# Self-attention projections: chunk order, a ring of four part buffers, merged stores, interleaved value tiles and earlier stack loads

**Profiler page.** One profiled execution on the slowest core, in us unless ns is written; L12 is line 12 of the kernel. 1 busy time (PEld: TensorE's weight loads), 2 busy tenths in 40 slices (PEclk: granted clock), 3 DMA queues, 4 the chain that ended last, 5 costly groups with the idle time before them and its releaser, 6 DMA issues. The chain is left out here.

```text
span 2695.9 us, 39760 instructions
## 1 busy us (share of the span) xinstructions
PE 2071.8 (77%) x11896; PEld 1540.7 (57%) x11897; DVE 1170.9 (43%) x2758; ACT 900.2 (33%) x1852; POOL 447.6 (17%) x363
## 2 busy tenths in 40 slices
PE   6689979255999997228999634999999971993398
PEld 5476847122232223217899532898898861683397
DVE  6856730835777773232333333222222214673122
ACT  2403421124777774002333210333333320440021
POOL 0100000001000000061222103445435520000422
PEclk9799989677999999558999865999999995995699
DMA  4002110022111110731212271222222211008111
GB/s 133 0 16 94 57 34 0 18 82 80 46 46 37 40 31 9 249 107 29 34 33 34 48 246 65 59 45 53 56 45 49 46 27 55 1 1 282 57 32 27
DMA packets 135158, 161.93 MB, mean 60 GB/s; under 512 B 25994, under 2 KB 114835, under 8 KB 135029
## 3 DMA queue, kind: packets, MB, share of 16 engines
q1 hardware_dynamic: 106709, 127.47, 14.8%
q0 software_dynamic: 28032, 32.60, 6.7%
q10 hardware_dynamic: 288, 0.39, 0.1%
HBM read 113.47 MB, written 58.82 MB: 64 GB/s over the span
## 5 line engine op out<-in xcount | busy, mean ns | idle before, releaser
L1454 PE MATMUL banks<-m_rowsT,x_normT 128*128 128x128 f32 x4032 | 486.6, 280 | 28.6 <-DVE m_rowsT L1516 14.7
L1454 PEld LDWEIGHTS banks<-m_rowsT,x_normT 128*128 128x128 f32 x4032 | 472.3, 195 | 58.7 <-issue 49.4
L1464 PE MATMUL banks<-e_w,m_hT 128*128 x2016 | 456.3, 379 | 2.5 <-ACT m_y L1549 2.5
L1464 PEld LDWEIGHTS banks<-e_w,m_hT 128*128 128x128 f32 x2016 | 373.2, 190 | 49.2 <-issue 3.7
L1539 ACT ACTIVATE m_hT<-banks,m_bias 128x128 f32<-128x128 f32 x848 | 241.7, 368 | 383.4 <-PE banks L1454 383.4
L1962 ACT ACTIVATE sh_pT<-banks 128x1024 f32<-128x1024 f32 x256 | 250.8, 1024 | 27.1 <-PE banks L1921 27.1
L1411 POOL DMA_INDIRECT scratch_acc<-m_y,m_ids x106 | 173.0, 1632 | 514.8 <-ACT m_y L1549 465.0
L1520 DVE COPY m_ids<-m_rows 128x1 int32<-128x1 int32 x126 | 19.3, 153 | 503.2 <-POOLq L1417 503.2
L1501 DVE TENSOR_SCALAR x_normT<-e_w 128x2048 f32 x129 | 159.4, 1236 | 147.6 <-PEq L1470 92.1
L1006 POOL DMA_INDIRECT scratch_rows<-x_norm,r_place x176 | 189.9, 1079 | 131.3 <-issue 53.0
L1986 DVE TENSOR_REDUCE sh_mhalf<-banks 128x1 f32<-128x512 f32 x308 | 194.2, 682 | 36.5 <-PE banks L1870 36.5
(11 more groups left out here) (324 smaller groups left out, 2647.3 us busy)
## 6 DMA issues: line engine op xcount, KB each, us to landing
e_w<-L_W SPq DMA_DIRECT2D x32, 1024.0 KB, 12.3
m_rows<-scratch_rows SPq DMA_DIRECT2D x126, 132.5 KB, 2.1
e_w<-L1f_W SPq DMA_DIRECT2D x16, 1024.0 KB, 12.0
a_bt<-bias SPq DMA_DIRECT2D x16, 616.0 KB, 3.8
scratch_parts<-sp_part SPq DMA_DIRECT2D x48, 128.0 KB, 1.9
sh_ks<-scratch_parts SPq DMA_DIRECT2D x96, 64.0 KB, 2.2
sh_qs<-scratch_parts SPq DMA_DIRECT2D x90, 64.0 KB, 2.3
scratch_acc<-x_resid SPq DMA_DIRECT2D x2, 2048.0 KB, 9.2
```

The lines of the kernel that those rows point to most:

```text
L1454: mm = pe.matmul(ps[:, H_BANK + f // 4, f % 4 * P:(f % 4 + 1) * P], w1_tile[:, u, k, f * P:(f + 1) * P], rowsT[:, u, k, :], start=(k == 0) ...
L1464: mm = pe.matmul(ps[:, Y_BANK, 0:D], hT[:, u, f, :], w2_sb[:, bass.ds(e, 1), f, :], start=(f == 0), stop=(f == FB - 1))
```

**Old kernel.**

| | us |
|---|---|
| median of 3 runs (2717.55 to 2722.61) | 2717.78 |
| the profiled execution's own time | 2697.85 |
| its span | 2695.9 |
| first projection matmul starts | 534.36 |
| first matmul of the attention stage starts | 643.5 |
| TensorE busy, of the span | 2071.8 (77%) |
| VectorE busy, of the span | 1170.9 (43%) |
| ScalarE busy, of the span | 900.2 (33%) |

**Reference program.**

```python
h = _layernorm(x, ln1_g, ln1_b)
qkv = h @ w_qkv + b_qkv
q, k, v = jnp.split(qkv, 3, axis=-1)          # each reshaped to (B, S, 16, 16)
scores = jnp.einsum('bshd,bthd->bhst', q, k) / np.sqrt(16)
attn = jax.nn.softmax(scores, axis=-1)
o = jnp.einsum('bhst,bthd->bshd', attn, v).reshape(B, S, D)
x = x + o @ w_o + b_o
```

**Patch.** The part buffers of the query and key chunks become one ring of four, with the three parts side by side, and one transfer of 384 KB stores all three parts of a chunk. The chunks go by batch and by group of 128 channels, keys ahead of queries, so that the first four chunks hold all that the first four steps of the attention read. Each chunk's matmuls are followed by those of one value tile, and VectorE adds the value bias of a tile between the chunks' operations. The key differences are formed once in each four chunks. The stack buffers are allocated outside the two stages; the 54 loads of the first three steps' stacks are issued in the projection stage from the seventh chunk on, five after each chunk's store, on the queue of the stores, and the stage's end waits for them. The ones rows of the stacks are set in the projection stage too, and the loads that ScalarE's queue issued are gone.

```diff
+        U = 4
+        sb_ = lambda n, shape, dt=F32: ctx.enter_context(nc.sbuf_tensor(f"sh_{n}", shape, dt))
+        qs = [sb_(f"qs{u}", [SR + PARTS, 2, SEQ], BF16) for u in range(U)]
+        ks = [sb_(f"ks{u}", [SR + PARTS, 2, SEQ], BF16) for u in range(U)]
+        kd = [sb_(f"kd{u}", [SR, 2, CH], BF16) for u in range(U)]
+        def stack_loads(s):
+            b, hp, u = s // (HEADS // 2), s % (HEADS // 2), s % U
+            channels = slice(hp * 2 * DK, (hp + 1) * 2 * DK)
+            loads = []
+            for j, (i, k) in enumerate(PROD):
+                at = slice(j * DK, (j + 1) * DK)
+                loads += [(kd[u][at, :, :], parts_d[k, channels, b * CH:(b + 1) * CH].rearrange("(h p) n -> p h n", p=DK)),
+                          (qs[u][at, :, :], parts[0, i, channels, b * SEQ:(b + 1) * SEQ].rearrange("(h p) n -> p h n", p=DK)),
+                          (ks[u][at, :, :], parts[1, k, channels, b * SEQ:(b + 1) * SEQ].rearrange("(h p) n -> p h n", p=DK))]
+            return loads
...
+            NQ, R = 4 * NCH, 4
+            chunks = [(j, 2 * b + c) for b in range(BATCH) for g in range(2) for j in (2 + g, g) for c in range(2)]
+            is_key = [j >= 2 for j, _ in chunks]
...
+            part, part_d = sb2("part", [P, R, PARTS, CH], BF16), sb2("part_d", [P, 2, PARTS, CH], BF16)
...
             @block.sync
             def _(sp):
                 w.wait(sp)
+                def store(n):
+                    j, c = chunks[n]
+                    sp.wait_ge(split, n + 1)
+                    sp.dma_start(parts[j // 2, :, (j % 2) * P:(j % 2 + 1) * P, c * CH:(c + 1) * CH].rearrange("i p n -> p i n"),
+                                 part[:, n % R, :, :]).then_inc(stored[n % R], 16)
                 def store_steps(m):
-                    j, b = 2 + m // 2, m % 2
+                    b, g = m // 2, m % 2
                     sp.wait_ge(d_split, m + 1)
-                    for i in range(PARTS):
-                        sp.dma_start(parts_d[i, (j % 2) * P:(j % 2 + 1) * P, b * CH:(b + 1) * CH], part_d[i][:, m % 2, :]).then_inc(d_stored[m % 2], 16)
+                    sp.dma_start(parts_d[:, g * P:(g + 1) * P, b * CH:(b + 1) * CH].rearrange("i p n -> p i n"),
+                                 part_d[:, m % 2, :, :]).then_inc(d_stored[m % 2], 16)
+                loads = [load for s in range(U - 1) for load in stack_loads(s)]
                 for n in range(NQ):
-                    j, c = n // NCH, n % NCH
-                    sp.wait_ge(split, n + 1)
-                    for i in range(PARTS):
-                        sp.dma_start(parts[j // 2, i, (j % 2) * P:(j % 2 + 1) * P, c * CH:(c + 1) * CH], part[i][:, n % 2, :]).then_inc(stored[n % 2], 16)
-                    if n >= K0 + 3 and n % 2:
-                        store_steps((n - K0 - 3) // 2)
+                    store(n)
+                    if n % 4 == 0 and n:
+                        store_steps(n // 4 - 1)
+                    if n == 6:
+                        for u in range(R):
+                            sp.wait_ge(stored[u], 16)
+                        sp.wait_ge(d_stored[0], 16)
+                    if n >= 6:
+                        for to, from_ in loads[(n - 6) * 5:(n - 5) * 5]:
+                            sp.dma_start(to, from_).then_inc(stacked, 16)
                 store_steps(3)
+                for to, from_ in loads[(NQ - 6) * 5:]:
+                    sp.dma_start(to, from_).then_inc(stacked, 16)
+                for u in range(R):
+                    sp.wait_ge(stored[u], NQ // R * 16)
                 for u in range(2):
-                    sp.wait_ge(stored[u], NQ // 2 * 48)
-                    sp.wait_ge(d_stored[u], 2 * 48)
+                    sp.wait_ge(d_stored[u], 2 * 16)
+                sp.wait_ge(stacked, 16 * len(loads))
             @block.tensor
             def _(pe):
                 w.wait(pe)
-                for n in range(NQ):
-                    j, c = n // NCH, n % NCH
+                def chunk(n):
+                    j, c = chunks[n]
                     if n >= 4:
                         pe.wait_ge(rest_done, n - 3)
-                    if n >= K0 + 4:
-                        pe.wait_ge(k_sb, n - K0 - 3)
+                        if is_key[n - 4]:
+                            pe.wait_ge(k_sb, sum(is_key[:n - 3]))
                     for k in range(KD):
                         mm = pe.matmul(ps[:, n % 4, :], wqkv[:, k, j * P:(j + 1) * P], core.xnT[:, k, c * CH:(c + 1) * CH],
                                        start=(k == 0), stop=(k == KD - 1))
                     mm.then_inc(mm_done, 1)
-                for t in range(NT):
+                def values(t):
                     if t >= 4:
                         pe.wait_ge(v_sb, t - 3)
                     for k in range(KD):
...
                                        start=(k == 0), stop=(k == KD - 1))
                     mm.then_inc(v_mm, 1)
+                for n in range(NQ):
+                    chunk(n)
+                    values(n)
             @block.gpsimd
             def _(pool):
                 pool.memset(vh[:, :, :, DK:DK + 1], 1.0).then_inc(ones, 1)
+                pool.wait_ge(ones, 1)
+                for u in range(U):
+                    pool.memset(ks[u][SR:SR + PARTS, :, :], 1.0).then_inc(ones_in, 1)
             @block.scalar
                 def high(n):
-                    j, u = n // NCH, n % 2
                     act.wait_ge(mm_done, n + 1)
-                    if n >= 2:
-                        act.wait_ge(stored[u], 48 * (n // 2))
-                    act.activation(part[0][:, u, :], ps[:, n % 4, :], ACT.Identity, bias=bqk[:, j:j + 1]).then_inc(high_done, 1)
+                    if n >= R:
+                        act.wait_ge(stored[n % R], 16 * (n // R))
+                    act.activation(part[:, n % R, 0, :], ps[:, n % 4, :], ACT.Identity, bias=bqk[:, chunks[n][0]:chunks[n][0] + 1]).then_inc(high_done, 1)
...
                 for n in range(NQ):
                     high(n)
-                    if n >= K0:
+                    if is_key[n]:
                         keys(n)
                     if n:
                         middle(n - 1)
-                    if n >= K0 + 2 and n % 2 == 0:
-                        step_high((n - K0 - 2) // 2)
-                    if n >= K0 + 3 and n % 2:
-                        step_middle((n - K0 - 3) // 2)
+                    if n % 4 == 2:
+                        step_high(n // 4)
+                    if n % 4 == 0 and n:
+                        step_middle(n // 4 - 1)
                 middle(NQ - 1)
-                step_high(3)
                 step_middle(3)
...
             @block.vector
                 w.wait(dve)
                 for n in range(NQ):
                     rest(n)
+                    if n % 4 == 1:
+                        step(n // 4)
+                        if n > 4:
+                            step_low(n // 4 - 1)
+                    if n % 4 == 3:
+                        step_rest(n // 4)
                     if n:
+                        values(n - 1)
                         low(n - 1)
-                    if n >= K0 + 3 and n % 2:
-                        step_low((n - K0 - 3) // 2)
-                    if n >= K0 + 2 and n % 2 == 0:
-                        step_rest((n - K0 - 2) // 2)
-                    if n > K0 and n % 2:
-                        step((n - K0) // 2)
+                values(NQ - 1)
                 low(NQ - 1)
-                step_rest(3)
                 step_low(3)
-                for t in range(NT):
-                    dve.wait_ge(v_mm, t + 1)
-                    dve.tensor_tensor(vh[:, t, :, 0:DK], ps[:, 4 + t % 4, 0:D].rearrange("p (h d) -> p h d", d=DK),
-                                      bv[:].rearrange("p (h d) -> p h d", d=DK), ALU.add).then_inc(v_sb, 1)
...
-                    for j, (i, k) in enumerate(PROD):
-                        sp.dma_start(kd[u][j * DK:(j + 1) * DK, :, :], steps(k)).then_inc(stack_in[u], 16)
-                        if s:
-                            sp.dma_start(qs[u][j * DK:(j + 1) * DK, :, :], rows(0, i)).then_inc(stack_in[u], 16)
-                        sp.dma_start(ks[u][j * DK:(j + 1) * DK, :, :], rows(1, k)).then_inc(stack_in[u], 16)
+                    for to, from_ in stack_loads(s):
+                        sp.dma_start(to, from_).then_inc(stack_in[s % U], 16)
...
-                for s in range(U - 1):
-                    load_stack(s)
...
                 u, h, t, half = s % U, c // (2 * KT), c // 2 % KT, c % 2
-                if c == 0:
-                    if s:
-                        pe.wait_ge(stack_in[u], 16 * 3 * len(PROD) * (s // U + 1) - (16 * len(PROD) if u == 0 else 0))
-                    else:
-                        pe.wait_ge(stack_in[u], 16 * 2 * len(PROD))
-                        pe.wait_ge(q_in, 16 * len(PROD))
+                if c == 0 and s >= U - 1:
```

(73 more changed lines are left out.)

**Outcome.** Faster: a run takes 1.6% less time than it did.

| | before | after |
|---|---|---|
| median (lowest to highest), 4 runs each | 2717.66 us (2709.96 to 2722.61) | 2675.07 us (2666.82 to 2676.28) |
| the profiled execution's own time | 2697.85 | 2675.59 |
| its span | 2695.9 | 2673.8 |
| first projection matmul | 534.36 | 540.0 |
| first matmul of the attention | 643.5 | 599.5 |

The kernel became faster: the ratio of the times is 0.9839, 95% interval 0.9809 to 0.987, a median 42.6 us lower. The stretch became 49.6 us shorter.

The account below looks back on a forecast made before the run. No engine bounds the 109 us; waits for stores do. Turns 16 + 31, filling 4 and end 7 make 58 us, so 51 less, minus 5 for the clock: 46 us less, 2672 us, range 2659 to 2687 us.

Parts of the forecast that it names:

- The stretch: First projection matmul to first attention matmul: 109 us before, forecast at 58 us, so 51 us would go.
- the ring: Projection stage: ScalarE idles 3.8 us before each high part until stores land; four buffers take the store off this loop.
- The pace of the turns: Projection stage, 16 turns: six of 2.7 us, then ten of 3.1 us, where the transfer queue may set the pace.
- the filling: Start of the projection stage: 4 us to fill the pipeline.
- 0.8 us for issuing a store: Transfer queue from the seventh chunk on: a store, perhaps 0.8 us, beside five loads, makes 3 us a turn.
- 0.42 us for a load: Transfer queue from the seventh chunk on: five loads of about 0.42 us each in every turn.
- The end of the stage: End of the projection stage: 7 us for the last parts, last stores, last loads and the barrier.
- The early loads: Between projection stage and attention: some 9 us until the first stacks are there, counted in the time that goes.
- The clock: Projection stage: 5 us taken off the 51 us gain for a clock below full in part of the stage.
- The other side: Last ten turns still gated by stores behind five loads: stage 116 us, kernel 2725 us; chance 0.02 slower by over 0.2%.

**Why the prediction was right in its sum, and which steps missed.**

**Main cause: the ring.** The prediction said that the stage was bound by no engine but by a two-deep buffer, since the high part of each chunk waited until the stores of the chunk two before had landed, and that four buffers take this off the path. That was right: before, ScalarE waited 43.7 us for stores in 12 waits, after, 3.4 us in 3. The kernel before with nothing but four part buffers took 2679.19 us against 2720.42 us beside it, ratio 0.9842 (0.9813 to 0.9872), and its stretch fell from 109.1 to 64.1 us. The rest of the change except the early loads, but with two buffers, left the kernel where it was: ratio 1.0001 (0.998 to 1.0021), with 57.5 us of waits for stores. With two buffers each turn contains a landing, because ScalarE's program puts the middle part of a chunk behind the next chunk's high part, which stands waiting for the store of the chunk before this one: before, a high part started at 562.97 us after 3.76 us of waiting, and the middle part of the chunk ahead of it followed only then:

```profile
563.55 0.61 ACT L1682 CAST sp_part<-sp_r 128x512 bf16<-128x512 f32 x1
```

The ring took 45 of the 49.6 us; the other 4.6 us came from the rest of the change, and no run splits them among merged stores, order of the chunks and value tiles between them.

**Merging the stores does not replace the buffers.** A store of 128 KB landed in 1.9 us in the median, before. One of 384 KB took 2.5 us where no stack loads ran beside it (the kernel with two buffers, and the one with all loads put back) and 2.8 us after, with the loads in the stage. So three times the bytes in one transfer cost 0.6 us more, and a merged store is still a wait of some microseconds for whoever needs its buffer. The Trainium skill (DMA: Bandwidth & Descriptors, section Anatomy of one DMA — SWDGE (gpsimd) path) puts about 2 us of a transfer that GpSimd issues down as fixed, mostly until the last byte's write is confirmed; the transfers here are SyncE's, and their 1.9 and 2.5 us have the same shape, mostly independent of the bytes.

**The pace of the turns: missed, too slow.** The prediction gave the last ten turns 3.1 us, because five loads and a store take longer to issue than TensorE's 2.6 us. TensorE kept 2.58 us a turn until its work was done, and ScalarE lost only 3.4 us in three waits for stores, all in the last three chunks. The queue did fall behind, but four buffers let the chunks run ahead of it: the last chunk's store was issued 5.7 us after its low part was done (586.1 to 591.8). The filling, the turns and the last parts took 46.7 us (540.0 to 586.7), where the prediction had 51 us for the filling and the turns alone. Its 0.8 us for issuing a store had no row behind it; the median was 0.40 us. Its 0.42 us for a load was short too, as issues followed each other every 0.47 us, and the two errors nearly cancel.

**The end of the stage: missed, too short.** Here the queue's lag came due. The prediction allowed 7 us for the last parts, the last stores and loads and the barrier; from the end of the last parts alone to the attention's first matmul it took 12.9 us (586.7 to 599.55), of which the queue, issuing one transfer about every 0.47 us, took 10.4 us until 597.1. With only the first step's 18 loads in the stage, the stretch fell from 59.5 to 50.1 us and the median to 2667.01 us. So the queue did set the end of the stage, as the prediction suspected, and at about its price: from the store of the seventh chunk (563.3 us) to the last issue it took 33.7 us, the key differences' stores and four last loads included, where the prediction had 31 us for ten turns. What it had wrong is that the engines would be held to that pace; the queue's lag was paid at the barrier, not in the turns.

**The early loads: missed.** The prediction counted the 9 us until the first stacks are there among what goes. With all loads put back behind the barrier the kernel took 2673.89 us, against 2675.07 us with all of them early, and the stretches are 58.0 and 59.5 us. What the loads saved behind the barrier, 8.7 us of waiting for the first stack, they cost ahead of it.

**The clock: the allowance was not needed.** The prediction took 5 us off for a clock below full in part of the stage. The granted clock was 1.00 from 540 to 583 us, while TensorE had work nearly all the time; it was 0.52 in the idle tail behind, where it costs no projection work.

**The sum.** The stretch was forecast at 58 us and measured at 59.5: turns too long by about 4 us and an end too short by about 6, so that the sum owes part of its closeness to luck. The allowance for the clock, which no run bears out, then brought the forecast of 46 us less near the measured median, 42.6 us less; that is luck too. The shortening of the stretch, 49.6 us, lies within the interval of the ratio (35 to 52 us of 2717.66); what the other 7 us are, scatter or a small cost elsewhere, stays open. In each of the four other kernels, too, the median, against 2720.42 us beside it, gained 4 to 10 us less than the stretch did against the same 109.1 us, so part of it may lie in the single execution from which the 109.1 us were read; no run shows that.

**The other side** was a store, queued behind five loads, that gates each of the last ten turns. That needs a buffer that does not come free in time; four were enough, but only just: the waits for stores came back in the last three chunks, 0.9 to 1.4 us each. Its price for a landing, 0.8 us, was too low; the landings took 1.9 us before and 2.8 us after in the median.

**What to carry to other kernels.**

Where an engine waits for the store of its own buffer once in every turn, count the buffers before anything else: the number of turns that a landing spans, with the issue queue's lag added, is the depth to try. Here two did not hide it, and four did but for 3.4 us; three was not tried. Work put on a transfer queue ahead of a barrier is hidden only if the queue is empty when the engines are; count its issues one after the other (here 0.47 us each): with 18 loads the queue was done with the engines, with 54 it was 10.4 us late. Move ahead only what the next stage reads first, and let the rest load beside that stage's first work.

**What the runs showed beyond that.**

Issuing a 384 KB store took SyncE's queue about as long as a 128 KB one: a median of 404 ns (359 to 581) after, of 433 ns before. So merging three stores into one takes about two thirds of their issue time off the queue: at these sizes its time went by the number of transfers, not by their bytes. The Trainium skill (DMA: Bandwidth & Descriptors, section Issuing engines are not separate DMA queues) says that what a second issuing engine saves is only the time of initiating, usually small beside the transfer. For the single load that agrees, 0.42 us to issue against about 2.3 us to land. But 36 of them took some 17 us of queue time together (36 x 0.47), and moving them out of the stage took 9.4 us off the stretch: initiating in sum, not the single transfer, set the end.

The profiled execution of before is no measure of the whole gain: its span is only 22.1 us longer than that of after, while the medians differ by 42.6 us. It was faster in a stage that the change does not touch, the second routed feed-forward, whose first product stands in these rows of the line's view (first and last start in us), of before, of after, and of the kernel with the loads put back and a ring of two:

```profile
L1454 PE MATMUL banks<-m_rowsT,x_normT x2176: 272/275/579, 1687.1 to 2206.7; 128*128 128x128 f32 x198
```

```profile
L1454 PE MATMUL banks<-m_rowsT,x_normT x2176: 272/275/583, 1645.2 to 2185.7; 128*128 128x128 f32 x198
```

```profile
L1454 PE MATMUL banks<-m_rowsT,x_normT x2176: 272/275/583, 1694.6 to 2240.4; 128*128 128x128 f32 x198
```

That work spans 519.6, 540.5 and 545.8 us. In the other three kernels it spans 539.6 to 546.2 us. The kernel with the ring of two takes as long as the kernel before and shows the long form too, so the 20 us most likely belong to that one execution of before, which at 2697.85 us was also faster than all four timed ones (2709.96 to 2722.61), and not to the change; why the stage ran in two lengths was not tried.
